# Expert passes: goal cells loaded with the rows, the first bias laid into PSUM by ScalarE, the second added as gates times b2

### What does this kernel compute?

```python
# x: 4 x 512 x 256 (2048 tokens); 16 experts, 4 of them for each token
x = x + 0.5 * ffn(layernorm(x))
x = x + attention(layernorm(x))
x = x + 0.5 * ffn(layernorm(x))

def ffn(x):
    t = rmsnorm(x) * norm_w
    logits = t @ gate_w.T + gate_b
    vals, idx = top_k(logits, 4)
    G = scatter of softmax(vals) at idx          # tokens x experts
    h = t @ w1[e].T + b1[e]                      # 512 wide
    act = gelu_like(min(h[::2], 7)) * (clip(h[1::2], -7, 7) + 1)
    y = act @ w2[e].T + b2[e]
    return x + sum over e of G[:, e] * y[e]
```

### Which lines change?

Each row load now brings all 272 words of a row, among them one goal cell per expert, and GpSimd copies the column of the slot's expert into `goal`; the separate goal transfer is gone. The first bias is no longer a matmul: ScalarE copies the scaled b1 row of the expert, spread over all partitions in `up_bias`, into the PSUM bank, and the products are added to it. `up_bias` is loaded by DMA from a DRAM copy, once for each pass. The second bias leaves the down product: the gates by expert are transposed for four token tiles at a time, and a matmul with b2 makes the whole bias (and the LayerNorm's offset) of a token tile, which the residual operation adds. Two of three y copies move from ScalarE to VectorE, and TensorE does the down product before the h transposes. `bias_at(s)` names a token tile in every third step, and `gates_at(s)` a group of four in every twelfth.

```diff
 def load_rows(n, row0):                                            # SyncE
-    sp.dma_start(rows[:, c, :], x_rows[m].bitcast(f16)[bass.ds(row0, P), 0:2 * H]).then_inc(loaded[c], 16)
-    sp.dma_start(goal[:, n % NG, :], cells[bass.ds(cell, P * ROW)]....[:, 0:1], ...).then_inc(loaded[c], 16)
+    sp.dma_start(whole[:, c, :], x_rows[m][bass.ds(row0, P), :]).then_inc(loaded[c], 16)
+def load_up_bias(r):                                               # 3 experts at a time, 6 times
+    sp.dma_start(up_bias[:, some, :]..., spread(b1_rows[some, :]...)).then_inc(stage_loaded[r], 16)
...
+def goals_of(n):                                                   # GpSimd, three slots ahead
+    e = pool.value_load(slot_tab[0:1, 1, n - FIRST:n - FIRST + 1], min_val=0, max_val=E - 1)
+    pool.wait_ge(loaded[c], 16 * (n // NX) + 16)
+    pool.tensor_copy(goal[:, n % NG, :], whole[:, c, H:][:, bass.ds(e, 1)]).then_inc(each("goal"), 1)
...
 def up(n, e):                                                      # TensorE
-    pe.wait_ge(each("b"), n - 1)
+    pe.wait_ge(each("up_bias"), n + 1)
-    pe.matmul(o, pick[:, bass.ds(e, 1), :]..., bias[:, 0:2 * INNER], start=True, stop=False)
 def down(n, e):
-    pe.matmul(o, pick[:, bass.ds(e, 1), :]..., bias[:, 2 * INNER:], start=True, stop=False)
+def bias_product(s, i):
+    pe.wait_ge(each("rT"), s + 2)
+    pe.matmul(bank[(s + 1) % 2][:, 0:H], byT[...], b2_parts[0:PARTS, :], start=True, stop=True)
 for s in range(FIRST, LAST + 2):
     up(s, held[s])
+    if gates_at(s) is not None:
+        turn_gates(s, gates_at(s))
+    if bias_at(s) is not None:
+        bias_product(s, bias_at(s))
     turn_rows(s + 2)
+    down(s - 2, held[s - 2])
     turn_h(s - 1)
-    down(s - 2, held[s - 2])
...
+def up_bias_in(n, e):                                              # ScalarE
+    act.wait_ge(each("b"), n - 1)
+    act.activation(bank[2 + n % 2], up_bias[:, bass.ds(e, 1), :]..., ACT.Copy).then_inc(each("up_bias"), 1)
 for s in range(FIRST, LAST + 2):
     gelu(s)
     rows_out(s + 2)
+    up_bias_in(s + 2, held[s + 2])
+    held[s + 3] = expert(s + 3)
+    if gates_at(s) is not None:
+        byT_out(s, gates_at(s))
     h_hi(s)
-    y_out(s - 2)
+    if by_act(s - 2):                                              # every third slot
+        y_out(s - 2)
...
 def residual(s, i):                                                # VectorE
-    dve.tensor_scalar(X[:, i, :], X[:, i, :], grow[:, i:i + 1], drop[:, i:i + 1], ALU.mult, ALU.add)
+    dve.wait_ge(each("bias_made"), m * NT + i + 1)
+    dve.scalar_tensor_tensor(X[:, i, :], X[:, i, :], grow[:, i:i + 1], bank[(s + 1) % 2][:, 0:H], ALU.mult, ALU.add)
 for s in range(FIRST, LAST + 2):
     clip_b(s)
     h_out(s)
     hT_out(s - 1)
+    if not by_act(s - 2):
+        y_out(s - 2)
+    if bias_at(s) is not None:
+        residual(s, bias_at(s))
     h_lo(s)
```

More of the change, by code:

```diff
@@ L82, in spread, with chained @@
         return vector.rearrange("(a n) -> a n", a=1).broadcast_to([n, vector.shape[0]])
-    def chained(eng, s, start=0):
-        count = [start]
+    steps_made = [0]
+    def chained(eng, s):
         def step(instruction):
-            count[0] += 1
+            steps_made[0] += 1
             instruction.then_inc(s, 1)
-            eng.wait_ge(s, count[0])
+            eng.wait_ge(s, steps_made[0])
         return step
@@ L100, in build @@
         w2s = keep("w2s", [P, E, 2, 2, H], f16)
-        bias = keep("bias", [P, 2 * INNER + H], f16)
-        pick = keep("pick", [P, E, P], f16)
+        b1_rows = nc.dram_tensor("b1_rows", (E, 2 * INNER), f32, kind="Internal").ap()
+        b2_parts = keep("b2_parts", [P, H], f16)
+        dense = keep("dense", [P, NT, E])
+        by_expert = keep("by_expert", [P, NT, PARTS], f16)
         ones16 = keep("ones16", [P, P], f16)
@@ L174, in moe @@
             skipped = tile("skipped", [P, E])
-            slot = tile("slot", [P, 3])
+            slot = tile("slot", [P, 2])
             first_tile = tile("first_tile", [P, 1])
-            rows = tile("row", [P, 8, ROW], u32)[:, :, :].rearrange("p c n -> p (c n)").bitcast(f16)[:, 0:NX * 2 * H]\
-                .rearrange("p (c n) -> p c n", c=NX)
+            whole = tile("row", [P, NX, ROW], u32)
+            rows = whole[:, :, 0:H].bitcast(f16)
             goal = tile("goal", [P, NG, 1], u32)
@@ L195, in moe, with stage_of, weights_in, gates_at @@
             y_stored = [each(f"y_stored{c}") for c in range(NY)]
+            stage_loaded = [sem(f"stage_loaded{j}") for j in range(NS)]
             if m == 0:
                 scattered = [route(f"scattered{c}") for c in range(NR)]
-                w_loaded = [ev(f"w_loaded{j}") for j in range(NS)]
                 padded = [ev(f"padded{c}") for c in range(4)]
             else:
-                y_back = [ev(f"y_back{c}") for c in range(NB)]
+                y_back = [sem(f"y_back{c}") for c in range(NB)]
+                back_in_layer_1 = [NT // 4 * 16 if c < 4 else 0 for c in range(NB)]
+            def stage_of(j):
+                return (j + 2) % NS
             def view1(j):
-                return stage[j % NS][:, 0:N1].rearrange("p (k n) -> p k n", k=HC)
+                return stage[stage_of(j)][:, 0:N1].rearrange("p (k n) -> p k n", k=HC)
             def view2(j):
-                return stage[j % NS][:, N1:].rearrange("p (k n) -> p k n", k=2)
+                return stage[stage_of(j)][:, N1:].rearrange("p (k n) -> p k n", k=2)
+            def weights_in(r):
+                return sum(stage_of(j) == r for j in range(E))
+            def gates_at(s):
+                g, t = (s - LEAD) // (3 * TPB), (s - LEAD) % (3 * TPB)
+                return g if 0 <= g < B and t == 0 else None
+            def bias_at(s):
+                i, t = (s - LEAD - 1) // 3, (s - LEAD - 1) % 3
+                return i if 0 <= i < NT and t == 0 else None
+            def by_act(n):
+                return n % 3 == 0
+            def y_done(n):
+                if by_act(n):
+                    return each("y_act"), n // 3 + 1
+                return each("y_dve"), n - n // 3
             def sync(sp):
@@ L212, in load_weights, with load_rows @@
                         sp.wait_ge(ev("lo_split"), j - NS + 1)
-                    sp.dma_start(stage[j % NS][:, 0:N1], w1[j]).then_inc(w_loaded[j % NS], 16)
-                    sp.dma_start(stage[j % NS][:, N1:], w2[j]).then_inc(w_loaded[j % NS], 16)
-                def place_of(n):
[L217 to L222, removed]
+                    sp.dma_start(stage[stage_of(j)][:, 0:N1], w1[j]).then_inc(stage_loaded[stage_of(j)], 16)
+                    sp.dma_start(stage[stage_of(j)][:, N1:], w2[j]).then_inc(stage_loaded[stage_of(j)], 16)
+                def load_up_bias(r):
+                    if m == 0:
+                        sp.wait_ge(ev("lo_split"), max(j for j in range(E) if stage_of(j) == r) + 1)
+                    some = slice(r * GROUP, min(E, (r + 1) * GROUP))
+                    sp.dma_start(up_bias[:, some, :].rearrange("p e n -> p (e n)"),
+                                 spread(b1_rows[some, :].rearrange("e n -> (e n)"))).then_inc(stage_loaded[r], 16)
+                def place_of(n):
+                    return sp.value_load(slot_tab[0:1, 0, n - FIRST:n - FIRST + 1], min_val=0, max_val=E * REGION + (E - 2) * P)
+                def load_rows(n, row0):
                     c = n % NX
@@ L266, in sync @@
                 for n in range(FIRST, LAST):
-                    load_rows(n, *(places[n] if n in places else place_of(n)))
+                    load_rows(n, places[n] if n in places else place_of(n))
+                    if m == 0 and 4 <= n < 2 + GROUPS:
+                        load_up_bias(n - 2)
                     if m == 0 and n == 14:
@@ L319, in gpsimd @@
                     pool.memset(ident16[:, :], 0.0).then_inc(later_made, 1)
-                    pool.memset(pick[:, :, :], 0.0).then_inc(later_made, 1)
-                    pool.memset(bias[:, :], 0.0).then_inc(later_made, 1)
+                    pool.memset(by_expert[:, :, :], 0.0).then_inc(later_made, 1)
+                    pool.memset(b2_parts[:, :], 0.0).then_inc(later_made, 1)
                     pool.wait_ge(later_made, 5)
+                    pool.memset(b2_parts[96:PARTS, :], 1.0).then_inc(later_made, 1)
+                    pool.wait_ge(later_made, 6)
                     pool.affine_select(ident16[:, :], ident16[:, :], [[-1, P]], ALU.not_equal, 1.0, 0, 1)\
                         .then_inc(later_made, 1)
[L325 to L328, removed]
                 for i in range(NT if m == 0 else 0):
@@ L336, in gpsimd @@
                     ahead.make_tables(pool)
+                def goals_of(n):
+                    c = n % NX
+                    e = pool.value_load(slot_tab[0:1, 1, n - FIRST:n - FIRST + 1], min_val=0, max_val=E - 1)
+                    pool.wait_ge(loaded[c], 16 * (n // NX) + 16)
+                    if n >= NG:
```

(138 more changed lines are left out.)

105 lines of the change are left out of this document (55 added, 50 removed).

### What did one profiled run look like?

How to read it: one execution, slowest core, us unless ns; L and a number is a source line. 1 busy time by engine, 2 the same in 40 slices (tenths; PEclk the granted TensorE clock), 3 DMA queues, 4 the chain that set the end, 5 groups by cost and what they waited for, 6 DMA issues and landing times.

```text
span 963.4 us, 22304 instructions
## 1 busy us (share of the span) xinstructions
PE 711.4 (74%) x5722; PEld 422.6 (44%) x5722; DVE 611.1 (63%) x1961; ACT 446.7 (46%) x974; POOL 330.5 (34%) x356
## 2 busy tenths in 40 slices
PE   2222099998899964777888898885079999999920
PEld 2222056665565641332343353434046666666610
DVE  5888145665565548478778778657236566666647
ACT  2644055555555542346646636551045555555510
POOL 3777713333332330401101122336613333333320
PEclk9999999999999985899998998987589999999975
DMA  9764535555445325552120225435433333333158
GB/s 303 292 227 164 192 89 164 163 166 169 141 132 144 97 64 166 172 175 85 53 68 19 88 72 163 146 113 216 174 90 101 101 98 105 95 94 97 32 163 274
DMA packets 120111, 131.63 MB, mean 137 GB/s; under 512 B 39596, under 2 KB 101525, under 8 KB 119864
## 3 DMA queue, kind: packets, MB, share of 16 engines
q1 hardware_dynamic: 101656, 91.11, 31.5%
q0 software_dynamic: 13728, 34.64, 9.9%
q10 hardware_dynamic: 4608, 4.46, 1.3%
HBM read 69.54 MB, written 64.21 MB: 139 GB/s over the span
## 4 chain that ended last, share of the span: by engine, by line
PE 51%; DVE 12%; issue 10%; SPq 9%; POOL 6%; ACT 5%; DMA 4%; ACTq 2%; DVEq 0%; POOLq 0%
PE banks L407 16%; PE banks L429 8%; POOL x_rows L333 6%; PE banks L389 3%; PE banks L416 3%; PE banks L403 3%; ACT w2s L1437 3%; PE banks L1214 3%; PE banks L1238 2%; DVE X L727 2%; PE banks L1280 2%; PE banks L1168 2%; SPq L218 2%; SPq L232 2%; SPq L217 2%
## 5 line engine op out<-in xcount | busy, mean ns | idle before, releaser
L341 POOL DMA_INDIRECT y_rows<-y,goal x158 | 155.6, 984 | 307.8 <-ACT y L499 274.6
L407 PE MATMUL banks<-w1s,rT 128*128 x948 | 233.5, 383 | 0.0
L689 DVE TENSOR_SCALAR pbh<-banks 128x256 f32<-128x256 f32 x158 | 67.1, 425 | 190.1 <-ACT pbh L485 190.0
L1600 DVE CUSTOM_DVE_ANT_0 pbh<-banks,maskq 128x128 bf16<-128x128 f32 (+3 forms) x256 | 113.1, 488 | 41.6 <-PE banks L1191 33.5
L407 PEld LDWEIGHTS banks<-w1s,rT 128*128 128x128 f16 x948 | 93.6, 99 | 96.9 <-issue 3.6
L1437 ACT ACTIVATE w2s<-banks 128x1024 f32<-128x1024 f32 (+3 forms) x128 | 89.8, 702 | 91.3 <-PE banks L1222 90.1
L429 PE MATMUL banks<-w2s,hsT 128*128 x948 | 129.2, 273 | 0.0
L485 ACT ACTIVATE pbh<-banks 128x256 f32<-128x256 f32 x158 | 60.7, 384 | 119.3 <-PE banks L407 119.2
L478 ACT ACTIVATE rT<-banks 128x512 f16<-128x512 f16 x158 | 93.6, 592 | 42.5 <-PE banks L389 42.4
L389 PE MATMUL banks<-ident,row 128*128 128x128 f16 x632 | 62.5, 222 | 49.7 <-DMA goal<-x_rows 49.6
L492 ACT ACTIVATE hsT<-pbh 128x256 f16<-128x256 f32 x158 | 65.8, 416 | 67.8 <-DVE pbh L697 67.5
(11 more groups left out here) (238 smaller groups left out, 1039.7 us busy)
## 6 DMA issues: line engine op xcount, KB each, us to landing
row<-x_rows SPq DMA_DIRECT2D x158, 128.0 KB
arena<-in_w SPq DMA_DIRECT2D x16, 512.0 KB, 6.5
w1s<-y_rows SPq DMA_DIRECT2D x16, 512.0 KB, 4.8
arena<-y_rows SPq DMA_DIRECT2D x16, 512.0 KB, 7.9
qk_split<-w1s SPq DMA_DIRECT2D x48, 128.0 KB
arena<-qk_split SPq DMA_DIRECT2D x64, 96.0 KB, 2.3
w_lent<-w1s SPq DMA_DIRECT2D x22, 256.0 KB
w1s<-w_lent SPq DMA_DIRECT2D x11, 512.0 KB
```

The costliest lines, as they stand in the source:

```text
L341: pool.indirect_dma_start(y_rows[m], bass.IndirectOffsetOnAxis(ap=goal[:, n % NG, :], axis=0), y[:, n % NY, :], None, bounds_check=K * T - ...
L407: mm = pe.matmul(o, rT[:, n % 2, 2 * r + k, :], w1s[:, bass.ds(e, 1), k, w, :], start=False, stop=(k == HC - 1 and w == 1))
L1600: dve.tensor_tensor_reduce(junk[:, (n * U + j) % 3, 0:W], query_bank[(n * U + j) % 3][:, 0:W], maskq[:, SEQ - W:], 1.0, -3e38, ALU.add, AL ...
```

### How fast was the old version?

| what | value |
|---|---|
| median of three runs | 964.34 us |
| profiled execution, its own time | 965.08 us |
| its span in the trace | 963.4 us |
| TensorE matmul busy | 711.4 us (74%) |
| VectorE busy | 611.1 us (63%) |
| ScalarE busy | 446.7 us (46%) |
| GpSimd busy | 330.5 us (34%) |
| row transposes of pass 0 | first at 120.7 us |
| row transposes of pass 1 | last at 913.0 us |

### Did it help?

The kernel now needs 6.2% less time.

The changed kernel takes 905.07 us (median of 8 runs, 903.76 to 907.61) against 964.8 us before: ratio 0.9383, 95% interval 0.9366 to 0.9401, 59.7 us less. The forecast was 920 us with a range of 908 to 937 us.

The account below looks back on a forecast made before the run. TensorE was taken to set the pace in both expert passes. Bias products 52, new TensorE work -5, waits -4, goal transfers 5 and bias table -4 gave 44 us saved, so 920 us, 80% range 908 to 937 us.

Parts of the forecast that it names:

- 0.33 us of a slot, 52 us: Both expert passes: TensorE loses two bias products, 0.33 us in each of 158 slots, worth 52 us; period 2.42 us.
- 5 us come back on TensorE: TensorE gains 32 products of gates with b2 (about 0.11 us) and 8 transpose groups (about 0.2 us), some 5 us.
- Of the remaining 9.5 us I expect 5 us back: First pass: TensorE waits 29.2 us for goal transfers, 19.7 us at the start; of the other 9.5 us, 5 us saved.
- 4 us for waits of the longer chain: Chain from an up product to its transposes grows by a y copy; the down product covers it, 4 us allowed.
- The bias table costs 4 us at the starts: Spreading the 4 MB bias table in each pass costs an estimated 4 us at the starts.
- The way to a slower kernel: GpSimd or ScalarE, reading the expert from a table, need over 2.75 us a slot; at 2.85 about 984 us; slower 0.04.

### Why was the prediction wrong?

The direction, the cause of the larger part and the period were right; the gain was put at 44 us and measured at 59.7 us. The main cause of the measured outcome is twofold and not additive. The two bias products left TensorE's array (0.325 us of each of 158 slots). And the single-word goal transfers left, each with the address that SyncE had to read and the load that it had to issue; they would have eaten most of the first gain in pass 0. In the kernel before, the bias products left out alone took 25.4 us off, the goal transfers removed alone 13.3 us, both together 62.8 us.

- **"0.33 us of a slot, 52 us": right.** The median period fell from 2.722 to 2.397 us, 50.7 us over the 156 periods of the two passes. The same fall appeared in pass 1 with the bias products simply left out and the order as before, and one product put back into the changed kernel added its full 0.216 us to the median period, 31.6 us in all. In the changed kernel TensorE sets the pace. The Trainium skill, "TensorE: Matmul & The Clock Gate", section "Step-by-step: what each phase is for", says that one column of the moving operand enters the array in each cycle; at the full 2.4 GHz (the granted clock was 1.00 in both passes) that gives an estimate of 0.32 us for the 768 columns of the two bias products, and the trace agrees with 0.325 us.
- **"5 us come back on TensorE": right.** The changed kernel's two passes take 380.9 us, and the kernel before with the goal column by GpSimd and no bias products 374.8 us: 6.1 us for the 32 products, the 8 groups of gate transposes and small waits.
- **"Of the remaining 9.5 us I expect 5 us back" from the goal transfers: this is the step that failed.** As a term beside the full 52 us it was worth 12.6 us: so much longer was pass 0 in the kernel before than 78 median periods, and with the transfers alone removed pass 0 went from 224.9 to 212.1 us. It was read from one row of waits, which holds only those put down to the matmuls of the transposes and not those of their weight loads, and only half of that row was expected back. The mechanism was missed too. The waits were not for slow transfers at a fixed price but for SyncE, which needed some 3.1 us for the table reads, the two loads and the store of split weights that it issues in most slots of pass 0, whether TensorE needed 2.72 or 2.40 us. In the stretch where these stores are issued, 20 slots took 60 to 62 us in all three kernels with goal transfers, and SyncE waited for nothing. So at the new pace the goal transfers cost 22.4 us in pass 0 and no longer 12.6: with them put back into the changed kernel pass 0 took 213.1 us instead of 190.7 us and the kernel 928.9 us. Without their removal the part of the 52 us that falls in pass 0 would hardly have been there: the bias products left out alone shortened pass 0 by 2.7 us.
- **"4 us for waits of the longer chain": nearly not needed.** Of the 6.1 us above, the estimate of 5.3 us for the products and transposes (32 times 0.11 and 8 times 0.22) leaves under 1 us for waits. The reason is the new order, which the prediction named as cover: with the old order put back the kernel took 919.6 us, 14.5 us more.
- **"The bias table costs 4 us at the starts": not seen, the second step that failed.** The start of pass 0 came 2.7 us earlier and the attention stretch was 1.2 us shorter, though the tables were loaded in both. In the changed kernel the first 14 slots took 34.6 us, and 34.0 us in the kernel before without goal transfers and bias products, which loads no table. What the table costs by itself was not tried.
- **The way to a slower kernel**, GpSimd or ScalarE over 2.75 us a slot because of table reads: did not come about. The extra product shows that neither held a period above TensorE's 2.40 us.
- **Not foreseen:** about 6 us outside the passes (2.7 before, 1.2 between, 2.3 after them). The 1.2 us show nothing: in the four kernels built on the one before this stretch took from 356.9 to 360.4 us. The end is 2.0 to 2.5 us shorter in all kernels built on the changed one; 1.5 us of it are argued from the trace to be the seven pauses of 0.21 us in the final sum. At the start GpSimd's first scatter came at 25.15 instead of 26.44 us; that was not taken apart.

Added up in the traces, against the forecast in brackets: array 50.7 (52), new work and waits of the two passes -6.9 (-9), goal transfers 12.6 (5), table 0 (-4), outside the passes 6.2 (0), some 62 us against 44. The goal term alone put right would have given about 912 us; the rest of the miss is the table and what was not foreseen.

### What carries over to other kernels?

When time is taken from the engine that sets the pace, ask what each stretch of the kernel would run at next. Count for this what every engine does in a slot, the one that only issues transfers as well: the profile's busy shares do not list SyncE and it showed no waits, and yet it had no time to spare. An engine that just keeps up can swallow the whole gain, and taking work from it is then worth more than the waits it causes today. Size waits by the sum of the periods less count times the median period, not by one row of waits. If an operation is moved onto an engine whose result the pacing engine awaits, put another piece of the pacing engine's own work in front of that wait.

### What did the runs show of the hardware?

- With a row load, a goal load and a store in each slot of pass 0, SyncE issued a slot's loads every 2.96 us in the median; the three issues took 0.33, 0.33 and 0.42 us, and 1.64 us went into reading two numbers from a table in SBUF and into registers. With the row and goal loads alone (pass 1) it took 2.17 to 2.20 us. The DMA engines were at a share of only 0.52 to 0.54 meanwhile. Why a single issue at times lasted 1 us or more is open.
- The Trainium skill, "DMA: Bandwidth & Descriptors", section "Rules for kernel authors", says that a strided last dimension becomes one descriptor per element. A goal transfer takes single words that lie 1088 B apart, and the trace agrees: packets under 512 B fell from 39,596 to 16,860, and the changed kernel with the goal transfers back had 39,612, which is 144 for each of the 158 transfers of 128 words (what the other 16 are is open).
- ScalarE could lay a 512-element row into a PSUM bank (0.60 us) and the matmuls added to it, with no cost in the period. At the start of each pass the kernel writes both banks once with a matmul; what happens without that was not tried. Reading the expert's number at run time before this copy on ScalarE, and before the column copy on GpSimd (0.19 us), cost no period either.
